# Two cross attentions and soft experts on one core: softmax sums inverted once for four pairs, transposed logits batched by 512 tokens, steps reordered

**Trace summary.** How to read it: one execution, slowest core, us unless ns; L and a number is a source line. 1 busy time by engine, 2 the same in 40 slices (tenths; PEclk the granted TensorE clock), 3 DMA queues, 4 the chain that set the end, 5 groups by cost and what they waited for, 6 DMA issues and landing times.

```text
span 1982.3 us, 26440 instructions
## 1 busy us (share of the span) xinstructions
PE 1646.0 (83%) x9224; PEld 784.3 (40%) x9224; DVE 1276.9 (64%) x2071; ACT 1156.8 (58%) x1930; POOL 160.4 (8%) x116
## 2 busy tenths in 40 slices
PE   3888887787999997588888787699998788787878
PEld 1333333254555542233333234455553235433443
DVE  5898885596444436699898469534443649634963
ACT  3777766355677765367677535567776346434543
POOL 0000000362000000000000056000000002000200
PEclk9999998899899998799999889889999799999999
DMA  3000000000000003000000000000000110001000
GB/s 144 0 18 0 18 1 0 0 2 2 1 1 1 1 5 115 1 1 18 17 1 1 0 1 2 1 1 1 1 1 22 46 40 2 1 26 60 2 1 21
DMA packets 9201, 28.68 MB, mean 14 GB/s; under 512 B 1008, under 2 KB 1136, under 8 KB 8432
## 3 DMA queue, kind: packets, MB, share of 16 engines
q1 hardware_dynamic: 9072, 26.97, 3.7%
HBM read 20.67 MB, written 6.29 MB: 14 GB/s over the span
## 4 chain that ended last, share of the span: by engine, by line
PE 50%; DVE 23%; issue 12%; ACT 10%; POOL 3%; DMA 1%; DVEq 0%; ACTq 0%; POOLq 0%; SPq 0%
PE banks_upper L1008 7%; PE banks_upper L283 6%; PE banks_lower L278 5%; DVE b_m L498 4%; PE banks_upper L884 3%; PE banks_upper L377 2%; DVE b_de L842 2%; PE banks_lower L1024 2%; DVE b_mx L543 2%; PE banks_lower L884 2%; ACT b_rs L293 2%; PE banks_upper L886 2%; PE banks_lower L1349 2%; PE banks_upper L885 2%; ACT b_rs L296 2%
## 5 line engine op out<-in xcount | busy, mean ns | idle before, releaser
L377 PE MATMUL banks_lower<-b_m,layer_weights 128*128 128x512 f32 x448 | 228.3, 641 | 66.1 <-DVE b_m L498 63.3
L278 PE MATMUL banks_lower<-x,wts 128*128 128x512 f32 x288 | 163.5, 696 | 75.9 <-DVE x L589 26.8
L1078 ACT ACTIVATE b_vs<-banks_upper,b_de 128x512 f32<-128x512 f32 x256 | 159.1, 685 | 85.3 <-PE banks_upper L886 85.3
L288 ACT ACTIVATE b_sq<-banks_lower 128x512 f32<-128x512 f32 x144 | 83.3, 595 | 193.8 <-PE banks_lower L278 193.7
L283 PE MATMUL banks_upper<-b_sq,wts 128*128 128x512 f32 x288 | 148.3, 639 | 25.2 <-ACT b_sq L288 25.2
L377 PEld LDWEIGHTS banks_lower<-b_m,layer_weights 128*128 128x128 f32 x448 | 85.7, 199 | 194.8 <-DVE b_m L498 104.8
L1008 PE MATMUL banks_upper<-b_vs,b_m 128*64 128x512 f32 x512 | 142.3, 632 | 0.0
L293 ACT ACTIVATE b_rs<-banks_upper,wts 128x512 f32<-128x512 f32 x144 | 99.0, 687 | 51.8 <-PE banks_upper L283 51.8
L278 PEld LDWEIGHTS banks_lower<-x,wts 128*128 128x128 f32 x288 | 57.1, 215 | 168.0 <-DVE x L589 41.5
L498 DVE SCALAR_TENSOR_TENSOR b_m<-b_sq,layer_weights,b_hp 128x512 f32<-128x512 f32 x160 | 109.9, 744 | 0.0
L283 PEld LDWEIGHTS banks_upper<-b_sq,wts 128*128 128x128 f32 x288 | 50.2, 202 | 122.6 <-ACT b_sq L288 109.4
(11 more groups left out here) (273 smaller groups left out, 3633.7 us busy)
## 6 DMA issues: line engine op xcount, KB each, us to landing
layer_weights<-layer_w SPq DMA_DIRECT2D x8, 836.5 KB, 6.1
context<-ctxT SPq DMA_DIRECT2D x4, 1024.0 KB, 10.0
wts<-w SPq DMA_DIRECT2D x1, 2933.5 KB, 9.7
x_in<-xT SPq DMA_DIRECT2D x8, 256.0 KB, 7.3
kept<-x_in SPq DMA_DIRECT2D x8, 256.0 KB, 2.3
residual<-x SPq DMA_DIRECT2D x8, 256.0 KB, 2.2
x<-residual SPq DMA_DIRECT2D x8, 256.0 KB, 3.6
x_in<-kept SPq DMA_DIRECT2D x8, 256.0 KB, 6.2
```

The source lines that it names most:

```text
L278: nc.tensor.matmul(A(g), W("center"), x_(g), start=True, stop=True).then_inc(centered, 1)
L288: nc.scalar.activation(flat("sq", g), A(g), ACT.Square).then_inc(squared, 1)
L377: return nc.tensor.matmul(out, lwt[l % 2][:, LW[name]:LW[name] + P], rhs, start=start, stop=stop)
L1078: nc.scalar.activation(h_(n), banks[4 + n % 3][:, :], ACT.Gelu, scale=stat("dinv", p)[:, k:k + 1]).then_inc(gelu_done, 1)
```

**Starting point.**

- time, median of 3 runs: 1984.71 us (1984.61 to 1986.05)
- time of the profiled execution: 1984.26 us
- its span in the trace: 1982.3 us
- TensorE (PE) busy: 1646.0 us, 83%
- VectorE (DVE) busy: 1276.9 us, 64%
- ScalarE (ACT) busy: 1156.8 us, 58%
- GpSimd (POOL) busy: 160.4 us, 8%
- chain that ended last: PE 50%, DVE 23%, issue 12%, ACT 10%, POOL 3%

**Task.**

```python
def _L0_xattn_ref(q, k, v, mask, wq, wk, wv, wo):     # H = 16 heads, DK = 8
    query, key_, value = ...                          # projections, rotary tables on query and key_
    scores = jnp.einsum('bhqd,bhkd->bhqk', query, key_) / jnp.sqrt(jnp.float32(DK))
    scores = jnp.where(mask == 0, jnp.float32(-1000000000.0), scores)
    attn = jax.nn.softmax(scores, axis=-1)
    x = jnp.einsum('bhqk,bhkd->bhqd', attn, value)
    return jnp.einsum('bsd,od->bso', x.transpose(0, 2, 1, 3).reshape(b, s, H * DK), wo)
# _L1_xattn_ref: the same with biases, without mask and rotary tables

def _L0_ffn_ref(x, gamma_x, gamma_slot, slot_embeds, w1, w2):
    xn = rms_norm(x, gamma_x)                         # (b, 64, 128)
    se = rms_norm(slot_embeds, gamma_slot)            # 8 experts x 64 slots = 512
    logits = jnp.einsum('bsd,etd->bset', xn, se)
    dispatch = jax.nn.softmax(logits, axis=1)         # over the tokens
    slots = jnp.einsum('bsd,bset->betd', xn, dispatch)
    processed = jax.nn.gelu(slots @ w1, approximate=False) @ w2
    combine = jax.nn.softmax(logits.reshape(b, s, e * t), axis=-1)   # over all slots
    return jnp.einsum('bnd,bsn->bsd', processed.reshape(b, e * t, d), combine)
```

**Change tried.** Attention: the sums of the exponentials of four pairs are gathered in one bank (a sliding window of `ones_of` puts each pair's sums on other rows, accumulated over the four pairs), inverted by one reciprocal, spread back over the head features by four matmuls with the constant `heads_of`, and multiplied into the four pairs' outputs at once. ScalarE copies each pair's unscaled output from the bank to `ot_`. TensorE transposes the probabilities before it projects the next values.

Soft experts: the columns of the logits are computed for one slot chunk and 512 tokens in one product of three matmuls, instead of four products for one pair; step n handles slot chunk n % 4 of token chunk n // 4, and runs up to five steps ahead of the pairs (`AHEAD`). Maximum, shift, exponential, sum and inverse go by the same steps; the dispatch weights are multiplied by their inverse sums on VectorE, and the Gelus lose their scale. The turned dispatch weights get two buffers. The order of transposes, down product, logits and combining products among the up products changes on TensorE, and with it ScalarE's and VectorE's.

```diff
+                if 0 <= p - 2 < PAIRS:
+                    r = p - 2
+                    pe.wait_ge(exp_done, att(i, a, r))
+                    if r >= 1:
+                        pe.wait_ge(pt_copied, att(i, a, r - 1))
+                    for j in range(HP):
+                        if j == 4 and r >= 6 and r % G == 2:
+                            pe.wait_ge(ot_done, chunk_at(i, a, (r - 6) // G))
+                        m = nc.tensor.transpose(banks[4 + j // 4][:, P * (j % 4):P * (j % 4) + P],
+                                                prob(r)[:, P * j:P * j + P], W("ident"))
+                    m.then_inc(p_turned, 1)
...
+                        for e in range(2):
+                            for quad in range(4):
+                                j = 2 * quad + e
+                                nc.tensor.matmul(banks[7][VB * quad:VB * quad + VB, 2 * P + SEQ * b:2 * P + SEQ * b + SEQ],
+                                                 v_of(r, b, j), pt_(r)[:, P * j + SEQ * b:P * j + SEQ * b + SEQ],
+                                                 start=(e == 0), stop=(e == 1), tile_position=(0, VB * quad))
...
                     for b in range(2):
                         for r in range(2):
...
-                                                 pt_(r)[:, P * j + SEQ * b:P * j + SEQ * b + SEQ],
-                                                 start=(e == 0), stop=(e == 1), tile_position=(0, VB * quad))
+                    if r % G == 0 and r >= G:
+                        pe.wait_ge(den_inv, chunk_at(i, a, r // G - 1))
                     for e in range(2):
                         for quad in range(4):
...
+                            at = 14 - (r % G * 2 + e) * 2
+                            m = nc.tensor.matmul(banks[6][VB * quad:VB * quad + VB, 0:P], W("ones_of")[:, at:at + VB],
+                                                 pt_(r)[:, P * j:P * j + P], start=(e == 0 and r % G == 0),
+                                                 stop=(e == 1 and r % G == G - 1), tile_position=(0, VB * quad))
                     m.then_inc(pv_done, 1)
+                if p >= G + 3 and (p - 3) % G == 0:
+                    pe.wait_ge(pt_copied, att(i, a, p - 2))
+                    spread_inverses(i, a, (p - 3) // G - 1)
+            pe.wait_ge(den_inv, chunk_at(i, a, G - 1))
+            spread_inverses(i, a, G - 1)
             if a == 1:
-                nc.tensor.matmul(banks[7][:, 3 * P:3 * P + 1], W("x1_o"), W("x1_bv"), start=True, stop=True).then_inc(bias_out, 1)
-            for g in range(G):
-                pe.wait_ge(ot_done, att(i, a, G * g + G - 1))
+                nc.tensor.matmul(banks[6][:, 3 * P:3 * P + 1], W("x1_o"), W("x1_bv"), start=True, stop=True).then_inc(bias_out, 1)
+            for g in range(G):
+                pe.wait_ge(ot_done, chunk_at(i, a, g))
                 nc.tensor.matmul(A(g), W(pre + "o"), ot_(g), start=True, stop=True).then_inc(projected_out, 1)
+
+        def spread_inverses(i, a, g):
+            for k in range(G):
+                m = nc.tensor.matmul(banks[5][:, P * k:P * k + P], W("heads_of")[:, P * k:P * k + P], rden_(g),
+                                     start=True, stop=True)
+            m.then_inc(inv_spread, 1)
...
+                if 0 <= p - 3 < PAIRS:
+                    r = p - 3
+                    g, t = pair_tokens(r)
+                    act.wait_ge(pv_done, att(i, a, r))
+                    nc.scalar.activation(ot_(g)[:, t:t + P], banks[7][:, 2 * P:3 * P], ACT.Copy).then_inc(ot_copied, 1)
...
+        def invert_sums(dve, i, a, g):
+            dve.wait_ge(pv_done, att(i, a, G * g + G - 1))
+            nc.vector.reciprocal(rden_(g), banks[6][:, 0:P]).then_inc(den_inv, 1)
+
+        def scale_outputs(dve, i, a, g):
+            dve.wait_ge(inv_spread, chunk_at(i, a, g))
+            dve.wait_ge(ot_copied, att(i, a, G * g + G - 1))
+            nc.vector.tensor_tensor(ot_(g), ot_(g), banks[5][:, :], ALU.mult).then_inc(ot_done, 1)
...
-                if 0 <= p - 3 < PAIRS:
-                    r = p - 3
-                    g, t = pair_tokens(r)
-                    dve.wait_ge(pv_done, att(i, a, r))
-                    nc.vector.reciprocal(rden_(r), banks[6][:, P:2 * P]).then_inc(den_inv, 1)
-                    dve.wait_ge(den_inv, att(i, a, r))
-                    nc.vector.tensor_tensor(ot_(g)[:, t:t + P], banks[6][:, 0:P], rden_(r), ALU.mult).then_inc(ot_done, 1)
+                if p >= G + 2 and (p - 2) % G == 0:
+                    invert_sums(dve, i, a, (p - 2) // G - 1)
+                if p >= G + 3 and (p - 3) % G == 0:
+                    scale_outputs(dve, i, a, (p - 3) // G - 1)
+            scale_outputs(dve, i, a, G - 1)
...
+        def columns_bank(n):
+            return banks[3 + n if 1 <= n <= 3 else 2]
...
-        def ed_(p):
-            return per["m2"][:, (p % 2) * SLOTS:(p % 2 + 1) * SLOTS]
+        def ed_(n):
+            q, c = n // SC, n % SC
+            return per[("mx", "nu")[q % 2]][:, c * CH:(c + 1) * CH]
+
+        def ed_pair(p, c):
+            return ed_(p // G * SC + c)[:, (p % G) * P:(p % G + 1) * P]
...
+            def columns(n):
+                q, chunk = n // SC, slice(P * (n % SC), P * (n % SC) + P)
+                pe.wait_ge(xn_split, i * (2 * G) + (2 * q + 2))
+                if n >= 4:
+                    pe.wait_ge(ed_arg, fp(i, 0 if n == 4 else n - 1))
+                if n >= AHEAD:
+                    pe.wait_ge(edt_split, fp(i, n - AHEAD))
+                product(columns_bank(n)[:, :], se_hi[:, chunk], xn_group(xn_hi, q), se_lo[:, chunk],
+                        xn_group(xn_lo, q)).then_inc(f_logitsT, 1)
...
             def turn_dispatch(p):
-                pe.wait_ge(ed_done, fp(i, p))
-                pe.wait_ge(ed_arg, fp(i, min(p + 1, PAIRS - 1)))
+                pe.wait_ge(ed_scaled, fp(i, p // G * SC + SC - 1))
+                pe.wait_ge(ed_arg, fp(i, min(p + AHEAD - 1, PAIRS - 1)))
                 for c in range(SC):
...
 
-            logits(0)
-            logits(1)
+            for n in range(SC):
+                columns(n)
+            rows(0)
+            rows(1)
+            columns(SC)
             turn_dispatch(0)
             turn_combine(0)
             for p in range(PAIRS + 1):
@@ -1036,22 +1096,24 @@
                     if p < PAIRS:
                         up(p, 2 * c)
                         up(p, 2 * c + 1)
+                    if c == 0 and p + 1 < PAIRS:
+                        turn_combine(p + 1)
+                    if c == 1 and p + AHEAD < PAIRS:
+                        columns(p + AHEAD)
                     if c == 2 and p >= 1:
+                        turn_sum(p - 1)
+                    if c == 2 and p + 1 < PAIRS:
+                        turn_dispatch(p + 1)
+                    if c == 3 and p >= 1:
                         down(p - 1)
-                    if c == SC - 1 and p + 2 < PAIRS:
-                        logits(p + 2)
-                    if p < PAIRS and c >= 1:
+                    if c == 3 and p + 2 < PAIRS:
+                        rows(p + 2)
+                    if c == 0 and p >= 1:
+                        combine(p - 1, STEPS - 2)
+                        combine(p - 1, STEPS - 1)
+                    elif c >= 1 and p < PAIRS:
                         combine(p, 2 * c - 2)
                         combine(p, 2 * c - 1)
-                    if c == 1 and p >= 1:
-                        turn_sum(p - 1)
-                if p + 1 < PAIRS:
-                    turn_dispatch(p + 1)
-                if p < PAIRS:
-                    combine(p, STEPS - 2)
-                    combine(p, STEPS - 1)
-                if p + 1 < PAIRS:
-                    turn_combine(p + 1)
...
 
+            def columns(n):
+                act.wait_ge(ed_arg, fp(i, n))
+                nc.scalar.activation(ed_(n), ed_(n), ACT.Exp).then_inc(ed_done, 1)
...
                 if n >= 4:
                     act.wait_ge(acc_done, fn(i, n - 4))
-                nc.scalar.activation(h_(n), banks[4 + n % 3][:, :], ACT.Gelu,
-                                     scale=stat("dinv", p)[:, k:k + 1]).then_inc(gelu_done, 1)
-
+                nc.scalar.activation(h_(n), banks[4 + n % 3][:, :], ACT.Gelu).then_inc(gelu_done, 1)
+
+            for n in range(SC):
+                columns(n)
             softmaxes(0)
...
             copy_turned(0)
             for p in range(PAIRS + 1):
                 for k in range(STEPS):
-                    if k == 4 and p >= 1:
+                    if k == 2 and p + 1 < PAIRS:
+                        copy_turned(p + 1)
+                    if k == 6 and p >= 1:
                         act.wait_ge(a_turned, fp(i, p - 1))
                         nc.scalar.activation(at_(p - 1), banks[3][:, :], ACT.Copy).then_inc(at_copied, 1)
                     if p < PAIRS:
                         gelu(p, k)
                 if p + 2 < PAIRS:
                     act.preload_act_table_set("natural_log_exp_and_others")
```

(111 more changed lines are left out.)

120 lines of the change are left out of this document (42 added, 78 removed).

**Outcome.** Faster: a run takes 2.2% less time than it did.

The kernel after takes 1941.38 us (median of 4 runs, 1940.57 to 1944.28) against 1985.38 us for the kernel before beside it: a ratio of 0.9776, 95% interval 0.9754 to 0.9797, so 44 us less.

| stage, us (first half / second half) | before | after | difference |
|---|---|---|---|
| soft experts | 252.1 / 252.1 | 238.0 / 238.1 | -28.1 |
| attention 0 | 103.5 / 103.6 | 95.4 / 95.3 | -16.4 |
| attention 1 | 84.1 / 84.0 | 81.1 / 81.1 | -5.9 |
| everything else | | | +10.3 |

The account below looks back on a forecast made before the run. VectorE was taken to bound both attentions, TensorE the soft experts. Attention -30 us and soft experts -16 us made -46 us: 1939 us, 1908 to 1963 us in 8 of 10 cases.

Parts of the forecast that it names:

- VectorE bounds, and 0.83 us a pair of its work goes: Both attentions: VectorE falls 0.83 us a pair; 0.7 us a pair gained in the first, 0.5 in the second, 38 us.
- sixteen pairs of each stage gain, and the spread of the inverses costs 0.3 us a group: Both attentions: gains over 64 pairs; new waits at 16 groups (0.3 us each) and longer stage ends give back about 8.
- the wide columns save 0.75 us a pair: Soft experts, logits' columns on TensorE: three 512-column matmuls need 0.7 us for 1.45, 24 us less over 32 pairs.
- the order of steps takes 0.2 us of waits for ScalarE: Soft experts' pairs: the evener order takes some 0.2 us a pair of TensorE's waits for ScalarE, 6 us less.
- the start costs 7 us more at each half: Soft experts' start: four batches on VectorE before the first up product, about 7 us more at each of two starts, 14 us.

**Why the prediction was right in its time and not in its parts.**

The forecast was 1939 us, the time is 1941.4 us. The agreement is partly luck: the attentions were forecast 30 us shorter and became 22 us shorter, the soft experts 16 and became 28, and unchanged stages, forecast at nothing, gave 6 us of these back. In the one of them that was looked at, 5.2 us longer in 412 us, TensorE's granted clock was lower (0.90, before 0.91) and its work the same.

**The main cause.** In the soft experts' pair loop TensorE bounds, busy 168.98 of 170 us before, and its pair went from 14.31 to 12.87 us. Two things did it, each shown by undoing it alone in the kernel after. With the wide column products of the logits (3 matmuls of 512 columns) cut back into 12 of 128, a pair with columns took 13.47 us, the stage 12.3 us more and the kernel 27 us more (ratio to the kernel before 0.9910 for 0.9776). With the transposes of the dispatch weights put back right ahead of their use, and the last two combining products behind them, which alone changed nothing, a pair took 13.50 us, the stage 9.5 us more and the kernel 11 us more (0.9832). The two effects, each undone alone, sum to 1.24 of the 1.44 us. A part of the loop's gain is work moved, not saved: the columns of five steps are computed at the start, so the last pairs take 11.94 us for 14.31, and the stage reaches its first addition to x 11.2 us later. The attentions give the other part of the gain: with the old attentions and the new soft experts the kernel took 1959.98 us, ratio 0.9879.

**Attention: VectorE bounds, and 0.83 us a pair of its work goes.** Right. In attention 0 a pair went from 4.98 us from scores to scores to 4.24 us on average over the same last nine steps, the groups' extra included, where 0.7 less was forecast; in attention 1 from 4.31 to 3.79 us, the forecast 0.5, and there TensorE took over as forecast, busy 53.56 of 54 us. In attention 0, too, two of every four steps take 3.79 us, and TensorE waits in neither.

**Attention: sixteen pairs of each stage gain, and the spread of the inverses costs 0.3 us a group.** This step failed, in two of its terms. The first pairs of a stage are not bound by VectorE: in attention 1 the first three steps took 3.0 to 3.2 us both before and after, the next two together 7.7 and 7.6 us, so ten steps gain, not sixteen. And the spread stands on TensorE in full there: four matmuls start 1.09 us before the next scores, as the timeline of after shows:

```profile
1644.72 1.16 PE L773 MATMUL banks_upper<-b_de,wts 128*128 128x128 f32 x8
1645.81 1.09 PE L708 MATMUL banks_lower<-b_m 64*64 64x512 f32 x8
```

Two such spreads stand between scores. Ten times 0.52 less two times 1.09 is 3.0 us, what an attention 1 stage gained (84.1 to 81.1). So 1.09 us a group stands where 0.3 was forecast. With three of the four matmuls left out, attention 1 was 2.3 and 3.6 us shorter. Attention 0 was only 0.7 and 0.6 us shorter: four pairs took 17.2 us either way, and TensorE waited longer for the keys that GpSimd spreads (1.05 us for 0.64). So what was taken off TensorE there was waited away. TensorE's own work for four pairs and a full spread is some 16.3 us (four times 3.79 and 1.09), so the 17.2 are set by the way over GpSimd and VectorE. Which of these two would have to become faster was not tried.

**Soft experts: the wide columns save 0.75 us a pair.** Right in mechanism and nearly in size: 1.45 us from first to behind last became 0.89, and the narrow ones brought 0.60 us a pair back. Missed was their worth at the start: with narrow ones it took 7.0 us more until the first pair was added to x. 2.0 of these came before the first up product. The 5.0 behind it hold two column products, each 0.60 us dearer, and the rest goes with TensorE's granted clock, 0.79 there where it was 0.92 with wide columns. No step of the forecast had the clock in it.

**Soft experts: the order of steps takes 0.2 us of waits for ScalarE.** The step that failed most: three times too small, and with half of the cause left out. In the kernel before, the wait is ScalarE's, as forecast. Four up products follow each other, a Gelu must free the bank of the fourth, and so the third and the fourth run one behind the other: the four took 2.62 us, where two up products side by side take 0.90. Timelines of before, TensorE and then ScalarE:

```profile
599.49 0.50 PE L884 MATMUL banks_upper<-soft_x_hi,dispatch_hi 64*128 64x512 f32 x2
...
600.39 1.16 PE L1024 MATMUL banks_lower<-b_e,wts 128*128 128x128 f32 x8
...
609.58 0.51 PE L884 MATMUL banks_upper<-soft_x_hi,dispatch_hi 64*128 64x512 f32 x2
...
610.38 0.39 PE L884 MATMUL banks_upper<-soft_x_hi,dispatch_hi 64*128 64x512 f32 x1
...
611.31 0.50 PE L884 MATMUL banks_upper<-soft_x_hi,dispatch_hi 64*128 64x512 f32 x1
...
612.20 1.08 PE L1008 MATMUL banks_upper<-b_vs,b_m 128*64 128x512 f32 x4
```

```profile
610.57 2.42 ACT L1078 ACTIVATE b_vs<-banks_upper,b_de 128x512 f32<-128x512 f32 x4 [0.36 <-PE banks_upper L886]
```

The first Gelu starts at 610.57, one takes 0.69 us, and the fourth product starts at 611.31. The half that was left out is VectorE's. With the dispatch transposes late and the combine transposes between the up products, TensorE waits 0.50 us for VectorE's split of the dispatch weights instead. Either order costs the same, 13.50 and 13.52 us. Moving only the combine transposes in the kernel before made it slower (ratio 1.0036), since it took the filling out of the first wait without shortening the chain. Putting only the combining products back in the kernel after changed nothing (0.9780). What did it is turning the dispatch weights half a pair ahead, into a second buffer. Whether the combine transposes must also stand between the up products, once the dispatch weights are early, was not tried.

On the pairs of up products, of 64 rows each: the Trainium skill says in TensorEngine Tiling (Array Packing), Key Properties, that different tiles of the array can load weights and multiply in parallel. The traces agree: in the lines above two together take 0.90 us up to the next instruction (599.49 to 600.39), and one alone 0.89 (611.31 to 612.20).

**Soft experts: the start costs 7 us more at each half.** Too small: 10.9 us. A batch of maximum, shift, sum, reciprocal and scaling took 2.88 us, as forecast, but VectorE is busy 24.48 us there for 15.28, 9.2 more. The four batches keep it for 11.5 us without a gap, and the row maximum that the second pair's rows hang on stands behind them, so that TensorE waits 9.09 us. No run put this order back, so how much of the 10.9 us is the work and how much its place is not shown.

**Not forecast at all:** the Gelu without a scale from memory is 600 ns for 685. The Trainium skill, in ScalarE: Activation LUTs, What ACT_TABLE_LOAD costs, gives some 93 ns for each pointer operand; the traces show 87, between the new kernel and the same with a column of ones for the scale (687 ns). It was the strongest rival, as eight times 0.087 us equals the 0.70 us that the column shape left open. With a scale of ones in memory a pair with columns lengthened by only 0.28 us and the stage by 2.6 us, so it explains little. The three single effects (0.60, 0.64 and 0.28) sum to 1.52 us, a little over the whole 1.44; they were not undone together.

**What to carry to other kernels.**

Where an engine is busy all of a stage, look whether its own steps are cheap in shape and side by side, and whether a chain through another engine ends right before its use: an operand that is made half an iteration ahead in a second buffer was worth as much here (0.64 us of 14.31) as four times wider matmuls (0.60). Two steps that fill each other's wait cannot be judged by moving one. Work taken off an engine counts only until the next engine bounds, and what the change puts on that engine is paid where it bounds: 1.09 us for four small matmuls in attention 1, and almost nothing in attention 0, where the way over two other engines was longer.

**What the runs showed of the hardware that was not expected.**

Twelve fp32r matmuls of 128 columns took 1.45 us of TensorE where three of 512 took 0.89 for the same product; a weight load of 0.19 us stands beside each of either, and the narrow ones start 0.11 us apart, the wide ones 0.23. Stages of unchanged code, with the same instructions, differed by up to 6.6 us of 370 between kernels. In the stretch that was looked at, 412 us long, the difference lay in TensorE's granted clock (0.91 and 0.90, TensorE busy 331.20 and 336.71 us for the same 665 matmuls). Narrow matmuls at the start of the soft experts were followed by a granted clock of 0.79 for 0.92. But the changed stages repeated to 0.1 us between the two halves in most runs, so stage lengths told effects of a few us apart that the whole time could not.
